# Cross attention with 32-wide heads: V projections, context transposes and output projection put at other steps

### What does this kernel compute?

```python
def _mha(x, y, wq, wk, wv, li1_w, li1_b, lnx_g, lnx_b, lny_g, lny_b, ...):
    xn = _ln(x, lnx_g, lnx_b)
    yn = _ln(y, lny_g, lny_b)
    q = jnp.einsum('bsc,hcd->bhsd', xn, wq)
    k = jnp.einsum('btc,hcd->bhtd', yn, wk)
    v = jnp.einsum('btc,hcd->bhtd', yn, wv)
    a = jax.nn.softmax(jnp.einsum('bhsd,bhtd->bhst', q, k) * D ** (-0.5), axis=-1)
    ...
    o = jnp.einsum('bhst,bhtd->bhsd', a, v)
    o = o.transpose(0, 2, 1, 3).reshape(x.shape[0], x.shape[1], H * D)
    x_out = x + o @ li1_w + li1_b
    ...
```

### Which lines change?

Only `segment32` changes, in the branch of the cross stage. The transposes of the context go from steps 16 and 23 to 15 and 22. Four of the seven V pieces move: from step 1 to 3, 8 to 9, 15 to 16 and 22 to 23; those at 10, 17 and 24 stay. The output projection goes from the end of step 3 to the end of step 2. No arithmetic changes.

```diff
@@ -905,10 +905,10 @@
                 put((0, 4, 5, 6, 6)[j], 1, "ln_stats", j=j)
                 put(8 + j, 2, "ln_apply", j=j)
             put(6, 2, "ln_rstd")
-            put(16, 1, "ctx", j=0)
+            put(15, 1, "ctx", j=0)
             put(19, 2, "x_turned")
-            put(23, 1, "ctx", j=1)
-        for j, i in enumerate((1, 8, 10, 15, 17, 22, 24)):
+            put(22, 1, "ctx", j=1)
+        for j, i in enumerate((3, 9, 10, 16, 17, 23, 24)):
             prepare(i, 1, True, "v", j=j)
         for quad in range(1, QUADS + 1):
             g, base, nxt = quad % QUADS, per_quad * (quad - 1), quad == QUADS
@@ -920,7 +920,7 @@
                     for k in (first, first + 1):
                         prepare(base + rel, 0, nxt, "unit", g=g, k=k, part=part, r=int(k == PAIRS32[-1][1][-1][1] + 1))
             prepare(base + 6, 1, nxt, "turn", g=g)
-        proj_at = (3, 2)
+        proj_at = (2, 2)
     if with_tail:
         put(*proj_at, "proj")
```

### Where does the old version spend its time?

The page is one execution under the profiler, slowest core; times in us unless marked ns, Lnnn a source line. Parts: engine busy times, 40 slices in busy tenths (PEclk is TensorE's granted clock), DMA queues, the critical chain, the costliest instruction groups (busy, mean ns, idle before and its releaser), DMA issues. The chain is left out here.

```text
span 7744.1 us, 186325 instructions
## 1 busy us (share of the span) xinstructions
PE 6905.5 (89%) x73814; PEld 3127.9 (40%) x73814; DVE 5900.1 (76%) x12885; ACT 4976.9 (64%) x9846; POOL 2321.0 (30%) x2368
## 2 busy tenths in 40 slices
PE   6999999977999998788769999999997789999979
PEld 2333333353333333344434444444444433333335
DVE  6888888856989897677657777777774378989955
ACT  4777888834888886444336666666654168888842
POOL 1222222111121220144435555555554112122100
PEclk9999999987999999788879999999999589999989
DMA  5344443104433431100110000000001154343400
GB/s 100 87 101 94 91 95 86 42 28 87 98 91 80 101 76 39 28 16 17 33 31 9 7 10 9 7 10 9 5 5 48 29 108 94 78 103 79 90 23 14
DMA packets 319829, 417.81 MB, mean 54 GB/s; under 512 B 56533, under 2 KB 238053, under 8 KB 318968
## 3 DMA queue, kind: packets, MB, share of 16 engines
q1 hardware_dynamic: 317432, 405.36, 23.0%
q10 hardware_dynamic: 1536, 0.53, 0.0%
HBM read 225.41 MB, written 174.66 MB: 52 GB/s over the span
## 5 line engine op out<-in xcount | busy, mean ns | idle before, releaser
L688 ACT ACTIVATE a_probs<-scores_ps 128x512 f32<-128x512 f32 (+2 forms) x5248 | 2822.0, 591 | 353.0 <-PE scores_ps L608 260.9
L747 DVE TENSOR_REDUCE a_unit_max<-bank 128x1 f32<-128x512 f32 x3072 | 2004.0, 684 | 179.0 <-PE bank L595 144.2
L625 PE MATMUL bank<-a_probs,a_v_sb 128*9 128x256 f32 (+1 forms) x20992 | 1613.7, 379 | 29.3 <-ACT a_out_sb L695 20.4
L1294 ACT ACTIVATE cross_probs<-scores_ps 128x512 f32<-128x512 f32 (+1 forms) x1792 | 869.2, 571 | 590.0 <-PE scores_ps L1189 590.0
L608 PE MATMUL scores_ps<-a_stack 64*128 64x256 bf16 (+1 forms) x10496 | 1130.7, 275 | 59.9 <-ACT a_probs L688 55.8
L1376 DVE TENSOR_REDUCE cross_unit_max<-bank 128x1 f32<-128x512 f32 x1536 | 979.1, 685 | 253.3 <-PE bank L1175 250.1
L747 DVE TENSOR_REDUCE a_unit_max<-scores_ps 128x1 f32<-128x512 f32 x1536 | 1050.1, 684 | 159.7 <-PE scores_ps L595 142.3
L595 PE MATMUL bank<-a_stack 63*128 63x512 bf16 (+2 forms) x3413 | 1039.4, 372 | 7.8 <-DMA a_stack<-a_stack_dram 2.4
L1460 POOL TENSOR_TENSOR cross_added<-cross_probs 128x1024 f32<-128x1024 f32 x384 | 906.0, 2359 | 327.3 <-PE bank L1222 241.4
L608 PEld LDWEIGHTS scores_ps<-a_stack 64*128 64x128 bf16 (+1 forms) x10496 | 372.8, 96 | 989.9 <-ACT a_probs L688 831.4
L512 POOL CAST a_parts<-a_qk 128x512 bf16<-128x512 f32 (+3 forms) x225 | 118.0, 525 | 1891.4 <-ACT a_qk L707 1811.9
(11 more groups left out here) (421 smaller groups left out, 10107.8 us busy)
## 6 DMA issues: line engine op xcount, KB each, us to landing
a_stack_dram<-a_parts SPq DMA_DIRECT2D x288, 400.2 KB, 4.3
a_stack<-a_stack_dram SPq DMA_DIRECT2D x256, 348.2 KB, 7.9
a_stack<-a_stack_dram SPq DMA_DIRECT2D x128, 444.2 KB, 10.1
a_ctxT<-in_ctxT SPq DMA_DIRECT2D x48, 400.2 KB, 4.8
a_stack_dram<-a_parts SPq DMA_DIRECT2D x288, 64.0 KB, 2.4
a_stack_dram<-a_parts SPq DMA_DIRECT2D x96, 128.0 KB, 2.3
f_x<-x_after_dram SPq DMA_DIRECT2D x32, 256.0 KB, 3.2
x_after_dram<-a_res SPq DMA_DIRECT2D x48, 128.0 KB, 4.5
```

The costliest lines, as they stand in the source:

```text
L625: ins = pe.matmul(out_bank[32 * h:32 * h + V8, q0:TOK], v[0:n, e.t, 4 * e.g + h, :], A.probs[0:n, held, o + q0:o + TOK], start=(e.t == 0), ...
L688: act.activation(by_pair(A.probs[0:n, b, a * 512:(a + 1) * 512])[:, :, q0:TOK], by_pair(score_bank[(2 * e.i + a) % 3][0:n, :])[:, :, q0:TO ...
L747: ins = dve.tensor_reduce(unit_max[:, e.g % 2, qt, 2 * a + j, c:c + 1], bank[:, 0:e.s.chunks[c][1]], AX.X, ALU.max)
L1294: act.activation(probs[0:n, b, h, 0:m, :].rearrange("p m q -> p (m q)"), score_bank[h][0:n, 0:m * TOK], ACT.Exp, scale=scale).then_inc(S[" ...
```

### What were the times without the change?

| | |
|---|---|
| median of 3 runs | 7749.67 us (7745.9 to 7759.02) |
| profiled execution | 7745.9 us, span 7744.1 us |
| PE busy over the span | 6905.5 us (89%) |
| DVE, ACT, POOL busy | 5900.1 (76%), 4976.9 (64%), 2321.0 (30%) us |
| cross stage, exponentials (L1294) | from 4007.7 to 5888.5 us |
| PE, DVE, ACT, POOL busy in 4300 to 4500 us | 188.16, 147.22, 124.19, 112.91 us |
| granted PE clock in 4300 to 4500 us | 1.00 |

### What was predicted before the run?

TensorE, busy about 94% of the cross stage, was taken to set the end by its in-order stream. Group losses of 0.8, 0.8, about 1.1 and 1.3 made 4.0 us, times 16 64 us, less slack: 7805 us, between 7765 and 7835.

### What happened to the run time?

Slower: a run takes 0.55% more time than it did.

| | before | after |
|---|---|---|
| median | 7757.78 us (7 runs, 7714.81 to 7765.03) | 7792.36 us (7 runs, 7775.87 to 7798.83) |
| ratio | | 1.0055, 95% interval 1.004 to 1.007: slower |
| profiled execution | span 7744.1 us | 7805.02 us, span 7803.3 us |
| cross stage, first to last start of the exponentials (L1294) | 4007.7 to 5888.5, 1880.8 us | 4023.5 to 5949.9, 1926.4 us |

The ratio and its interval take in all fast executions on record, 26 of the kernel after; the two medians of seven alone are 34.6 us apart, a ratio of 1.0045.

A forecast was written before the change was run, and what follows sets the result against it.

The forecast's parts named there:

- The exponentials pace the emptied step: Second step of each group: next scores wait for ScalarE's four exponentials, so it shrinks from 4.07 to about 3.58 us only.
- V costs more than its matmuls: At V's new steps: 1.06 us of V plus 0.4 us because a unit waits for VectorE's copy of V.
- The split of 2.04 us: From V's start to the next scores: about 1 us for sums and two maximum units, 1.06 V, 0.4 waiting.
- V doesn't fill the wait behind the normalisation: Step behind the normalisation: V starts only after the existing 1.14 us wait, so it fills none of it.
- The way to the other side: V and projection fill the wait behind the normalisation: about 1 us per group, 64 us saved, 7690 us; faster 0.07.
- The projection costs nothing: Output projection, moved a step earlier in the cross stage: claimed to cost nothing that the prediction could see.
- When the copy of the sums starts: ScalarE's copy of finished sums: 0.65 us earlier in the first two groups, unchanged or up to 0.25 later in the last.
- the slack that was taken off at the end: Whole cross stage: a little slack possibly missed, taken off the summed 64 us; no size of its own given.

### Why was the prediction right, and where its size was off?

The change made the kernel slower, as forecast: 7792 us (ratio 1.0055, interval 1.004 to 1.007) where 7805 was said, between 7765 and 7835. In the cross stage a batch of 28 steps, seven for each of its four groups of heads, lasts 2.97 us longer, and there are 16 batches. The main cause: V's projections left a step in which they filled time that TensorE has to spend anyway, and went to steps in which they fill none. With V in the second step of a group, that step took 4.07 us; without it, it took 3.57. In the first two groups 1.36 us of V and of waiting ahead of it had gone and only 0.50 us came back, because TensorE's next scores wait for ScalarE's four exponentials. V itself costs its full 1.06 us at the new place and 0.37 us more in a wait for VectorE's copy of it. In the last two groups the context transposes take V's old place, and there the wait behind the normalisation grew (1.14 to 1.54 us in the fourth).

Point by point:

- **The exponentials pace the emptied step: right, and shown.** The forecast was 3.58 us with 0.9 us of TensorE left empty; it is 3.57, with a wait of 0.99 us for the exponentials in the first two groups. When they were shortened from 2.06 to 1.21 us in the second step of every group alone, that step fell to 2.71 us in the first two groups of the new order and a batch gained 1.69 us, while in the old order neither the step nor the batch changed by more than 0.01. So some 1.7 of the 2.97 us that the change costs a batch pass through these exponentials, by the scores that wait for them and by the copy of the sums that ScalarE does behind them. In the last two groups the limit takes little by itself, since the context transposes fill the step: it only fell to 3.53 and 3.41 us.
- **V costs more than its matmuls: right, and shown.** The forecast was 0.4 us beside V's 1.06, for a unit of row maxima that waits for VectorE's copy of V. With that copy cut short, every step with a whole V piece was 0.36 to 0.39 us shorter; the four new places make up 1.48 us a batch. Where V stood before, at the second step, no unit followed it in the step: the copy ended at 4816.96 and the next unit started at 4817.94. The split of 2.04 us by which the prediction came to the 0.4 doesn't add up: about 1 us for the sums and two units, 1.06 for V and 0.4 for the wait make 2.46. It is the 1 us that was too large, 2.04 - 1.06 - 0.37 leaves 0.61, and it didn't enter the forecast. This and the point above were measured one at a time and their sum, 3.2 us, is not meant to be exact: cutting one moves the other.
- **V doesn't fill the wait behind the normalisation: right.** In the step after the emptied one TensorE waits for a reduction that VectorE reaches only after its reciprocal (1.75 us) and multiply (0.42 us). V needs the bank that this reduction frees, so it stands behind the wait, which in the fourth group is 1.54 us ahead of it where the context transposes had 1.14. The way to the other side that the prediction named, V and the projection filling about 1 us of that wait in every group and 7690 us, didn't occur.
- **The projection costs nothing: wrong when it moves alone, and nearly right inside the change.** Moved alone it cost 0.5 us a batch: it fills nothing of the wait, and the step that it leaves is then paced by its exponentials at 3.57 us. With V's 1.43 us in it that step lasts 4.56, so the rest of it would take 3.13, and about 0.4 of the 0.5 us are this limit (an estimate from these lengths). In the whole change a V piece has come to that step and fills it. No run leaves the projection alone out of the change; the first group, which has it, lost 0.70 us, and the second, with the same move of V and no projection, 0.61.
- **When the copy of the sums starts: the term that was mis-sized.** ScalarE copies a group's finished sums out behind the exponentials of the emptied step, and the normalisation hangs on it. In the first two groups it was forecast 0.65 us earlier and came 0.83 us earlier (3.38 us after the step's first scores against 4.21); they lost 0.70 and 0.61 us where 0.8 each was said. In the last two it was put up to 0.25 us later and came earlier, by 0.17 us in the third (4.04) and 0.09 in the fourth (4.12); they lost 0.77 and 0.93 us where 1.1 and 1.3 were said. The sum was 4.0 us where 2.97 came, 64 us where the stage grew by 45.6; only the slack that was taken off at the end, for which no reason was given, brought the forecast to 55. The trace shows what made the copy early. Added at their full lengths, the exponentials' end (3.51) and the two context copies (0.59 and 0.41) would put it at 4.51 in the fourth group. But four exponentials with records of 0.60 us take 2.06 us, and the first context copy is on record 0.13 us before the exponentials' end. Operations that follow each other on ScalarE overlap here by 0.1 us or more, so adding lengths gives too much.

That the two halves of the change are independent is measured: with only the first two groups and the projection moved a batch was 1.32 us longer (ratio 1.0026, interval 1.0012 to 1.0039), with only the last two 1.67 us (1.0041, interval 1.0024 to 1.0058), together 2.99, against 2.97 for the whole.

### What carries over to other kernels?

Before moving side work out of a crowded step of a software pipeline, look for the step's second limit: here, in a step with two key tiles, the next scores started 3.57 us after the last ones when TensorE had less to do, and work below that line is free where it stands. Work put behind an existing wait added to it in full here. To fill the wait, work would have to stand in front of it and be independent of what ends it; no run here tried that. When a group of operations is to be put in a sum, take the distance of their starts from the timeline, not the mean length times their number.

### What did the runs show of the hardware that was not expected?

VectorE's operations with two inputs in SBUF are held back here while GpSimd adds two tensors in SBUF. The clearest case is the output bias (L1404, 128x128), which the cross stage runs twice a batch: its records last between 0.277 and 1.817 us in the kernel before. Of the 32, the 17 that no addition of GpSimd overlaps last 0.28 us, and the 15 that one overlaps last 1.54 us or more, all ending 0.15 us behind it. VectorE and GpSimd before:

```profile
4853.69 2.35 POOL L1460 TENSOR_TENSOR cross_added<-cross_probs 128x1024 f32<-128x1024 f32 x1 [2.02 <-ACT cross_probs L1294]
4854.65 1.75 DVE L1404 TENSOR_TENSOR cross_x_res<-cross_x_res,cross_b_out 128x128 f32<-128x128 f32 x2
```

and after:

```profile
4886.76 2.35 POOL L1460 TENSOR_TENSOR cross_added<-cross_probs 128x1024 f32<-128x1024 f32 x1 [1.20 <-ACT cross_probs L1294]
...
4888.21 1.24 DVE L1404 TENSOR_TENSOR cross_x_res<-cross_x_res,cross_b_out 128x128 f32<-128x128 f32 x2
```

Both times VectorE's pair, the held one and the one after it, ends shortly behind GpSimd's addition, 0.36 us (4856.40 against 4856.04) and 0.34 us (4889.45 against 4889.11), whenever it began. The reciprocal, which has one input, lasts 1.752 to 1.755 us in all its 64 records of the stage, with GpSimd at work or not. The Trainium skill, "SBUF — State Buffer", section "Who interferes with whom", says that such a VectorE instruction takes its second input through the read interface that it shares with GpSimd and contends with a GpSimd instruction that reads SBUF; these ends agree. No step length shows that it cost the change anything. But where the exponentials of the second step were shortened as a trial, it took back part of the gain: in the second group the multiply of the normalisation then lasted 0.94 us where its shortest is 0.42, and the step behind the shortened one grew from 5.44 to 6.05 us.

The overlap of ScalarE's operations, 0.60 us records of which four take 2.06 us, gives (4 x 0.60 - 2.06) / 3 = 0.11 us for each pair. The Trainium skill, "ScalarE: Activation LUTs", section "What ACT_TABLE_LOAD costs", has about 93 ns for it; the trace agrees roughly, with 0.11.
